# A full-height product ahead of each pair of 32-row score passes on TensorE

## Chip, cores and metric

One Trainium2 chip, one of its cores. The metric is device microseconds (us) of the whole kernel; lower is better.

## What is computed

Eight sequences of 512 tokens go through three stages. Stage 1 (the "tok" layer) has four small attentions, each with a softmax over 512 keys and a head width of 8; the four results of 64 channels are added in pairs and concatenated to 128 channels. Stage 2 adds a class token, normalises, and runs an attention with 8 heads whose weights are sigmoids, not a softmax. Stage 3 normalises and adds a mixture of 8 experts, of which each token takes two.

```python
scores = jnp.einsum('bld,bmd->blm', q, k) / scale          # stage 1, four attentions, D = 8
w = jax.nn.softmax(scores, axis=-1)
...
logits = jnp.einsum('bhid,bhjd->bhij', q + rel_content_bias, k)   # stage 2
attn = jax.nn.sigmoid(logits)
...
vals, idx = jax.lax.top_k(probs, K)                        # stage 3, K = 2 of 8 experts
h = jax.nn.relu(xf @ W1e + b1e); y = h @ W2e + b2e
```

## The kernel before

The program is one long list of steps, PLAN, made ahead of time by a planner that weaves the stages of the eight sequences (n = 0 to 7) into each other by rough lengths and due times. Every engine walks the same list and takes its own part of each step; semaphores connect the parts. So the order on every engine is fixed, and an engine that waits for one step holds up all steps behind it on that engine. While sequence n is in stage 2, sequence n+1 is in stage 1, and from n = 3 on expert tiles are woven in between.

The change lies in the step `max`, which is the first half of the softmax of stage 1. The four attentions are packed in the 128 rows (partitions) of `qs` and `kz`, 32 rows each. For each sequence there are eight `max` steps: four query tiles t of 128 tokens, and for each the attentions in pairs k = 0, 1. Here the eight `max` steps of a sequence are called its score block. One step is:

- TensorE (PE): two passes (L1201), one for each attention of the pair, each with 32 rows, 128 columns of queries and 512 keys, into two banks of the ring `W`. They read different rows of the array.
- VectorE (DVE): the negated row maximum of both banks (L966, `nm`).
- ScalarE (ACT): two exponentials with row sums (L668), in place, followed by the read of each accumulator. The last of them frees the two banks.

The ring `W` has six banks and almost all results of PE pass through it in the order of PLAN. A `max` step takes two, so three pairs fit; the fourth pair's passes wait until ACT has finished with the first. The passes are not needed again: the later step `exp` (L1215) makes the scores anew, transposed.

Behind each score block PE goes on with what the planner put there: from sequence 4 on an expert product (L1307), then stage-2 scores (L1244, `tanh`, 64 rows per head, three products for each of two heads), the products of the sigmoids with the values (L1256, `use`), a second expert product (L1312), and `shift` (L1206), which brings the maxima into the rows of the scores. ACT's copy of `shift` (L698) is the next that waits for PE. In sequence 0 there is no other work yet, and `shift` follows the block at once.

`mm` is TensorE's matmul; `start=True` overwrites what stands in the bank, and `slot(s, r)` is the bank of pass r.

Of the kernel before, what the change touches and what calls it, by code (L numbers as in the profile page):

```python
# [303 lines left out]
def slot(s, j=0):  # L304
    return W_SLOT[s] + j


def tile(t):
    return slice(t * P, (t + 1) * P)


def build(nc, A):
    with ExitStack() as ctx:
        def sb(name, shape, dt=F32):
            return ctx.enter_context(nc.sbuf_tensor(name, shape, dt))
# [24 lines left out]
        kz = sb("kz", [P, L], F32R)  # L340
        kk = sb("kk", [P, L], F32R)
        qs = sb("qs", [P, L], F32R)
# [40 lines left out]
        W = ctx.enter_context(nc.psum_tensor("W", [P, RING, L], F32))  # L383
# [55 lines left out]
        def wait(eng, s, k):  # L439

            if k > 0:
                eng.wait_ge(s, k)
# [5 lines left out]
        def wait_read(eng, s):  # L448

            wait(eng, w_read[slot(s)], W_READ[s])  # L450
# [659 lines left out]
        def _(pe):  # L1110
            mm, tr = nc.tensor.matmul, nc.tensor.transpose
# [57 lines left out]
            for s in PLAN:  # L1169
# [24 lines left out]
                elif kind == "max":  # L1194
                    t, k = divmod(i, 2)
                    if i == 0:
                        wait_read(pe, ("k", 0, n))
                        wait_read(pe, ("q", 0, n))
                    for r in range(2):
                        own = slice((2 * k + r) * ROWS, (2 * k + r + 1) * ROWS)  # L1200
                        ins = mm(W[:, slot(s, r), :], qs[own, tile(t)], kz[own, :], start=True, stop=True)  # L1201
# [6 lines left out]
                elif kind == "exp":  # L1208
                    k, t = divmod(i, LT)
# [27 lines left out]
                elif kind == "tanh":  # L1237
                    j, t = i // 8 * 2 + i % 2, i % 8 // 2
# [7 lines left out]
                elif kind == "use":  # L1246
                    k, t = divmod(i, LT)
# [6 lines left out]
                    for j in range(H // HALVES):  # L1254
                        band = slice(j * ROWS, (j + 1) * ROWS)
                        ins = mm(AC[band, :], vz[:, n % 2, t, H // HALVES * k + j, :], te[:, (4 * group + j) % TRING, :],  # L1256
                                 start=t == 0, stop=t == LT - 1)
                    ins.then_inc(te_used, 1)
                elif kind == "av":
                    k, t = divmod(i, LT)  # L1260
# [4 lines left out]
                    for r in range(2):  # L1265
                        ins = mm(Y[r * C:(r + 1) * C, :], v1[:, t * ATT + 2 * k + r, :], xe[:, (2 * pair + r) % XRING, :],  # L1266
                                 start=t == 0, stop=t == LT - 1)
# [41 lines left out]
                elif kind == "fy":  # L1309
                    wait_read(pe, ("fu", i, B))  # L1310
                    for f in range(FB):
                        ins = mm(w[:, 0:D], hs[:, i % 2, f, :], weights_of(i)[:, FW_W2 + f * P:FW_W2 + (f + 1) * P],  # L1312
                                 start=f == 0, stop=f == FB - 1)
# [51 lines left out]
```

## Time and profile before

| | |
|---|---|
| median of 3 runs | 758.26 us (758.16 to 760.88) |
| the profiled execution | 758.81 us |
| its span, first to last instruction | 756.8 us |
| mean granted TensorE clock | 0.898 of full speed |
| PE busy | 646.2 us, 85% |
| ACT busy | 447.0 us, 59% |
| DVE busy | 386.2 us, 51% |
| share of the chain that ended last | PE 65%, ACT 11%, issue 8%, DVE 8% |

PE is a matmul, PEld the load of its stationary operand, DVE is VectorE, ACT is ScalarE. A granted clock of 1.00 is 2.4 GHz and 0.50 is 1.2 GHz; a value between them is a mean over a stretch that has both. A line of a timeline gives start, duration, engine, source line, operation, what is written from what, the shape, how many instructions are merged, and in brackets how long the engine sat idle before it and who ended that. The chain of waits is read back from the last instruction, each piece to what released it.

### The profile page before, as it was taken

The numbers are of one execution on the slowest core, as the hardware profiler recorded it, in microseconds if no ns is written. First come the engines' busy times: TensorE is split into PE (matmuls) and PEld (weight loads), VectorE is DVE, ScalarE is ACT, GpSimd is POOL, SyncE is SP. The second block draws the span as 40 slices with busy tenths as digits, with TensorE's granted clock in tenths as the row PEclk, the third lists the DMA queues.
The fourth block names the chain that finished last, engine by engine and source line by source line (L and its number), as shares of the span: only waits on it lengthen the run. The fifth ranks groups of instructions, "written<-read, shape, count | busy, mean of one in ns | idle before, by whom it ended". The sixth has DMA issues, their size and how long they took to land.

```text
span 756.8 us, 12372 instructions
## 1 busy us (share of the span) xinstructions
PE 646.2 (85%) x3950; PEld 410.8 (54%) x3950; DVE 386.2 (51%) x1187; ACT 447.0 (59%) x907; POOL 169.2 (22%) x202
## 2 busy tenths in 40 slices
PE   5898898799879888998899979997999998859850
PEld 2465435443534455456446645574458667859850
DVE  4536405842674476357634764366526653633325
ACT  4525874766487558755775477657765654425530
POOL 1000000004104000421042204220333263454430
PEclk8578799799979998999799969996999999989995
DMA  9500000000000600212122312130224548876848
GB/s 250 115 2 15 0 1 1 15 1 28 15 1 26 220 15 17 87 52 83 35 68 77 95 34 62 50 117 1 73 69 131 170 137 320 292 172 231 267 137 323
DMA packets 35757, 72.00 MB, mean 95 GB/s; under 512 B 7092, under 2 KB 18910, under 8 KB 35696
## 3 DMA queue, kind: packets, MB, share of 16 engines
q1 hardware_dynamic: 29680, 60.05, 26.2%
q0 software_dynamic: 4416, 8.48, 3.3%
q10 hardware_dynamic: 1600, 2.70, 1.1%
q8 instruction: 33, 0.54, 0.3%
q14 instruction: 28, 0.23, 0.1%
HBM read 60.03 MB, written 16.42 MB: 101 GB/s over the span
## 4 chain that ended last, share of the span: by engine, by line
PE 65%; ACT 11%; issue 8%; DVE 8%; DMA 5%; POOL 3%; SPq 1%; ACTq 0%; POOLq 0%; DVEq 0%
PE W L1244 11%; ACT W L668 8%; PE W L1307 8%; PE W L1312 7%; PE AC L1256 7%; PE Y L1266 6%; PE W L1165 3%; POOL Xs L599 3%; PE W L1167 2%; PE W L1166 2%; PE W L1215 2%; PE W L1192 2%; PE W L1187 2%; PE W L1183 2%; DVE nm L966 2%
## 5 line engine op out<-in xcount | busy, mean ns | idle before, releaser
L676 ACT ACTIVATE te<-W 128x1024 f32<-128x1024 f32 x128 | 125.5, 1029 | 36.7 <-PE W L1244 36.6
L1244 PE MATMUL W<-qk 64*128 64x512 f32 x768 | 118.8, 439 | 8.7 <-issue 5.3
L636 POOL DMA_INDIRECT Z<-ys,fr x72 | 72.2, 1002 | 232.2 <-DVE ys L1095 220.9
L731 ACT ACTIVATE hs<-W,fw 128x128 f32<-128x128 f32 x260 | 74.2, 370 | 69.4 <-PE W L1307 69.2
L1244 PEld LDWEIGHTS W<-qk 64*128 64x128 f32 x768 | 72.9, 199 | 47.5 <-issue 20.6
L668 ACT ACTIVATE W<-W,nm 128x512 f32<-128x512 f32 x128 | 85.1, 686 | 9.8 <-DVE nm L966 9.6
L599 POOL DMA_INDIRECT Xs<-rows,posu x64 | 61.6, 963 | 117.9 <-DVE posu L806 100.5
L1307 PE MATMUL W<-fx,fw 128*128 128x128 f32 x520 | 75.0, 290 | 12.3 <-DVE fx L1086 6.0
L662 ACT ACTIVATE xe<-W 128x1024 f32<-128x1024 f32 x64 | 63.7, 1025 | 33.9 <-PE W L1215 33.9
L1307 PEld LDWEIGHTS W<-fx,fw 128*128 128x128 f32 x520 | 67.3, 200 | 28.8 <-issue 24.3
L966 DVE TENSOR_REDUCE nm<-W 128x2 f32<-128x1024 f32 x64 | 76.8, 1222 | 7.9 <-PE W L1201 5.0
L1093 DVE TENSOR_TENSOR ys<-W,fw 128x128 f32<-128x128 f32 x65 | 18.8, 290 | 111.3 <-PE W L1312 106.1
L1256 PE MATMUL AC<-te,vz 128*32 128x512 f32 x512 | 71.3, 630 | 2.0 <-ACT AT L687 2.0
L1312 PEld LDWEIGHTS W<-fw,hs 128*128 128x128 f32 x520 | 65.3, 196 | 14.1 <-issue 13.3
L1312 PE MATMUL W<-fw,hs 128*128 128x128 f32 x520 | 72.1, 283 | 1.0 <-ACT hs L731 1.0
L1201 PE MATMUL W<-kz,qs 32*128 32x512 f32 x128 | 40.4, 661 | 37.9 <-ACT W L668 35.8
L1266 PE MATMUL Y<-xe,v 128*64 128x512 f32 x256 | 66.0, 625 | 0.4 <-ACT xe L662 0.2
L569 POOL TENSOR_TENSOR sm<-sm,con 128x4 f32<-128x4 f32 x16 | 16.6, 1038 | 164.6 <-DVE sm L761 164.5
L1201 PEld LDWEIGHTS W<-kz,qs 32*128 32x128 f32 x128 | 16.8, 242 | 58.4 <-ACT W L668 53.0
L1029 DVE SCALAR_TENSOR_TENSOR qk<-W,bias,qk 128x512 fp32r<-128x512 f32 x32 | 23.9, 748 | 20.2 <-ACT qk L716 20.0
L993 DVE TENSOR_TENSOR x<-W,den 128x256 f32<-128x256 f32 x16 | 6.7, 421 | 52.4 <-PE W L1221 37.0
L1266 PEld LDWEIGHTS Y<-xe,v 128*64 128x64 f32 x256 | 14.6, 138 | 33.7 <-issue 19.2
(237 smaller groups left out, 962.2 us busy)
## 6 DMA issues: line engine op xcount, KB each, us to landing
fw<-fwd SPq DMA_DIRECT2D x65, 578.0 KB, 4.4
fr<-Xs SPq DMA_DIRECT2D x72, 65.0 KB, 2.0
fwd<-in_w SPq DMA_DIRECT2D x2, 2048.0 KB, 14.9
qk<-Z SPq DMA_DIRECT2D x8, 512.0 KB, 7.1
qk<-fwd SPq DMA_DIRECT2D x7, 578.0 KB, 8.3
xin<-in_xT SPq DMA_DIRECT2D x8, 256.0 KB, 2.8
out<-te ACTq DMA_DIRECT2D x8, 256.0 KB, 4.2
Z<-ys,fr POOLq DMA_INDIRECT x72, 3.0
```

The lines of the kernel that those rows point to most:

```text
L599: g.indirect_dma_start(Xs, bass.IndirectOffsetOnAxis(ap=posu[:, k, t:t + 1], axis=0), rows[:, k, t, :], None).then_inc(xs_done[n], 16)
L636: g.indirect_dma_start(Z, bass.IndirectOffsetOnAxis(ap=fr[:, i % RBUF, P:P + 1].bitcast(U32), axis=0), ys[:, i % YBUF, :], None, bounds_ch ...
L662: a.activation(xe[:, at:at + 2, :], W[:, slot(s):slot(s) + 2, :], ACT.Exp).then_inc(w_read[slot(s)], 1)
L668: ins = a.activation(W[:, slot(s, r), :], W[:, slot(s, r), :], ACT.Exp, bias=nm[:, t, c0:c0 + 1], accum_out=den[:, t, k, r:r + 1])
L676: a.activation(te[:, at:at + 2, :], W[:, slot(s):slot(s) + 2, :], ACT.Tanh, scale=0.5 * float(DK) ** -0.5).then_inc(w_read[slot(s)], 1)
L731: ins = a.activation(hs[:, i % 2, f, :], W[:, slot(s), tile(f)], ACT.Relu, bias=weights_of(i)[:, FW_B1 + f:FW_B1 + f + 1])
L966: v.tensor_reduce(nm[:, t, c0:c0 + ROWS + 1:ROWS], W[:, slot(s):slot(s) + 2, :], AX_X, ALU.max, negate=True).then_inc(max_ready, 1)
L1244: ins = mm(W[:, slot(s, r), :], kp[head, j, tile(t)], qp[head, j, :], start=part == 0, stop=part == 2)
L1256: ins = mm(AC[band, :], vz[:, n % 2, t, H // HALVES * k + j, :], te[:, (4 * group + j) % TRING, :], start=t == 0, stop=t == LT - 1)
L1266: ins = mm(Y[r * C:(r + 1) * C, :], v1[:, t * ATT + 2 * k + r, :], xe[:, (2 * pair + r) % XRING, :], start=t == 0, stop=t == LT - 1)
L1307: ins = mm(w[:, tile(f)], weights_of(i)[:, f * P:(f + 1) * P], fx[:, i % 2, :], start=True, stop=True)
L1312: ins = mm(w[:, 0:D], hs[:, i % 2, f, :], weights_of(i)[:, FW_W2 + f * P:FW_W2 + (f + 1) * P], start=f == 0, stop=f == FB - 1)
```

## The change

Ahead of the two passes of every `max` step PE makes one more product: all 128 rows of `qs` for the same query tile against all 128 rows of `kz`, into the bank of the first pass. The first pass, with `start=True`, overwrites it. Nothing reads it and it signals nothing. There are 8 sequences x 8 steps = 64 of them, and nothing else differs; lines behind it move by one.

```diff
                     if i == 0:
                         wait_read(pe, ("k", 0, n))
                         wait_read(pe, ("q", 0, n))
+                    mm(W[:, slot(s, 0), :], qs[:, tile(t)], kz[:, :], start=True, stop=True)
                     for r in range(2):
                         own = slice((2 * k + r) * ROWS, (2 * k + r + 1) * ROWS)
                         ins = mm(W[:, slot(s, r), :], qs[own, tile(t)], kz[own, :], start=True, stop=True)
```

On PE, the score block of sequence 6 and what follows it stood before as:

```order
L1201 MATMUL W<-kz,qs 128x512 x16
L1307 MATMUL W<-fx,fw 128x128 x4
L1244 MATMUL W<-qk 128x512 x12
L1256 MATMUL AC<-te,vz 32x512 x4
L1312 MATMUL W<-fw,hs 128x128 x4
L1206 MATMUL W<-con,nm 128x128 x4
```

and the end of it stands now, with the new product at L1199, as:

```order
L1199 MATMUL W<-kz,qs 128x512
L1202 MATMUL W<-kz,qs 128x512 x2
L1199 MATMUL W<-kz,qs 128x512
L1202 MATMUL W<-kz,qs 128x512 x2
L1308 MATMUL W<-fx,fw 128x128 x4
L1245 MATMUL W<-qk 128x512 x12
```

The sixteen passes in a row have become eight groups of three; everything behind them keeps its order.

On PE at the start of the program (sequence 0) the block stands directly ahead of `shift`, before:

```order
L1192 MATMUL W<-wv,xin 128x256 x4
L1201 MATMUL W<-kz,qs 128x512 x16
L1206 MATMUL W<-con,nm 128x128 x4
L1118 MATMUL AC<-con,te 128x64 x8
L1121 MATMUL Y<-biasT,te 128x1 x8
```

and now (its end):

```order
L1199 MATMUL W<-kz,qs 128x512
L1202 MATMUL W<-kz,qs 128x512 x2
L1207 MATMUL W<-con,nm 128x128 x4
L1118 MATMUL AC<-con,te 128x64 x8
L1121 MATMUL Y<-biasT,te 128x1 x8
```

Here, too, only the new products have come in between. The rows of the other engines are the same.

## Rows read from the trace of the kernel before

**Rows 1.** The page: busy time; granted clock in 40 slices; costliest groups, the maxima's row.

```profile
PE 646.2 (85%) x3950; PEld 410.8 (54%) x3950; DVE 386.2 (51%) x1187; ACT 447.0 (59%) x907; POOL 169.2 (22%) x202
...
PEclk8578799799979998999799969996999999989995
...
L966 DVE TENSOR_REDUCE nm<-W 128x2 f32<-128x1024 f32 x64 | 76.8, 1222 | 7.9 <-PE W L1201 5.0
```

**Rows 2.** The chain of waits at sequence 6's block: start us, us, what.

```profile
434.52 8.14 ACT W L668 x24
...
442.70 2.07 PE W L1307 x8
```

**Rows 3.** Busy time by stretch, two blocks and the work right behind.

```profile
core 0: us, PE busy (x) PEld busy (x) DVE busy (x) ACT busy (x) POOL busy (x), PEclk, DMA share, GB/s
...
80.90:86.50 5.60, 5.56 (x23) 2.76 (x24) 0.99 (x2) 4.44 (x10) 0.00 (x0) 0.50 0.00 0
...
432.60:442.70 10.10, 5.08 (x17) 2.09 (x16) 9.33 (x13) 8.77 (x27) 0.00 (x0) 0.60 0.01 2
442.70:448.40 5.70, 5.70 (x26) 3.79 (x28) 3.31 (x14) 5.43 (x14) 0.00 (x0) 0.50 0.00 0
```

**Rows 4.** The timeline of PE at sequence 6's block.

```profile
430.02 1.66 PE L1244 MATMUL W<-qk 64*128 64x512 f32 x12
...
432.60 1.12 PE L1201 MATMUL W<-kz,qs 32*128 32x512 f32 x6
436.11 0.79 PE L1201 MATMUL W<-kz,qs 32*128 32x512 f32 x2 [2.39 <-ACT W L668]
...
442.70 2.07 PE L1307 MATMUL W<-fx,fw 128*128 128x128 f32 x8 [0.45 <-ACT W L668]
444.71 2.93 PE L1244 MATMUL W<-qk 64*128 64x512 f32 x12
```

**Rows 5.** The timeline of DVE and ACT around the same block.

```profile
433.16 0.19 DVE L773 TENSOR_TENSOR rt<-rt,sm 128x32 f32<-128x32 f32 x1
...
436.94 5.24 DVE L966 TENSOR_REDUCE nm<-W 128x2 f32<-128x1024 f32 x4 [0.19 <-PE W L1201]
...
438.51 0.68 ACT L668 ACTIVATE W<-W,nm 128x512 f32<-128x512 f32 x1
...
451.02 0.59 ACT L698 CAST trnd<-W 128x512 fp32r<-128x512 f32 x1 [2.31 <-PE W L1206]
```

**Rows 6.** The chain of waits, products of 128 rows x 512 at either clock.

```profile
58.46 0.43 PE W L1166
...
64.12 0.23 PE W L1167
```

**Rows 7.** Timelines at the blocks of sequences 0, 1 and 2.

```profile
23.00 2.04 PE L1206 MATMUL W<-con,nm 128*128 128x128 f32 x8 [1.63 <-DVE nm L970]
...
25.08 0.58 ACT L698 CAST trnd<-W 128x512 fp32r<-128x512 f32 x1 [0.64 <-PE W L1206]
...
71.45 5.95 DVE L966 TENSOR_REDUCE nm<-W 128x2 f32<-128x1024 f32 x5 [0.99 <-PE W L1201]
...
139.35 1.23 DVE L966 TENSOR_REDUCE nm<-W 128x2 f32<-128x1024 f32 x1 [1.53 <-PE W L1201]
```

**Rows 8.** Groups by line on ACT, the copy of `shift`: busy us, mean ns, idle before.

```profile
L698 ACT CAST trnd<-W 128x512 fp32r<-128x512 f32 x8 | 4.7, 589 | 12.0 <-PE W L1206 12.0
```

**Rows 9.** Busy time by stretch, away from the score blocks.

```profile
42.20:45.50 3.30, 3.23 (x40) 2.64 (x41) 0.23 (x2) 0.60 (x2) 0.00 (x0) 1.00 0.01 2
45.70:53.40 7.70, 7.70 (x37) 7.37 (x35) 4.90 (x19) 0.00 (x0) 1.64 (x2) 0.50 0.00 1
...
188.90:192.40 3.50, 2.14 (x20) 0.58 (x12) 1.70 (x6) 1.50 (x3) 0.74 (x2) 1.00 0.02 5
```

**Rows 10.** The timeline, weight loads in and behind the block of sequence 6.

```profile
436.08 0.31 PEld L1201 LDWEIGHTS W<-kz,qs 32*128 32x128 f32 x2 [2.67 <-ACT W L668]
...
450.82 0.19 PEld L1166 LDWEIGHTS W<-xl,wqh 128*128 128x128 f32 x1
```

## Prediction

> **What bounds the kernel now.** I read the page first. PE is busy 85% of the span, and the row of the granted clock dips again and again [rows 1]. The dips are not spread out: of the eight score blocks each one has a stretch at 1.2 GHz in it or behind it, and apart from the set-up at the start and the last 90 us there is no other. So I read one block closely, that of sequence 6, in the chain of waits, then in the timeline, then in stretches with their clock.
>
> Inside the block ACT is the bound. The chain runs for 8.14 us through ACT's exponentials, 24 instructions for six pairs, which is 1.36 us a pair [rows 2]. PE needs 0.79 us of that for the two passes at the low clock and is idle for the rest [rows 4]; DVE needs 1.22 us [rows 1]. Behind the block PE is the bound: 5.70 us busy out of 5.70 at a clock of 0.50 [rows 3], and ACT then waits 2.31 us for PE's `shift` [rows 5]. The reader is to see that the clock costs nothing where it is lost, in the block, and something where it has not yet come back. The same 12 products of `tanh` take 2.93 us there and took 1.66 us ahead of the block [rows 4].
>
> **What one added product costs.** The trace has products of the same size, 128 rows by 512. In a row of them each moves the chain on by 0.43 us at the low clock and by 0.23 us at the high one [rows 6]. So 64 of them are at most 64 x 0.43 = 27.5 us of PE time, and none of it need be on the path. Whether it is depends on the slack in the block. The fourth pair's passes end at 436.11 + 0.79 = 436.90; DVE's first maximum behind that starts at 436.94 and takes 1.22, to 438.16; ACT, which comes from the pairs ahead, starts on this pair at 438.51 [rows 1, 4, 5]. The slack is 0.35 us. At the high clock 0.23 fits. At the low clock 0.43 is over by 0.08, once for each turn of the three pairs that the ring holds; there are two such turns in a block (pairs 4 and 7), so 0.16 us at the most.
>
> The start of a block is a second place. In sequence 6 the first maximum cannot start before DVE has finished a small routing operation at 433.16 + 0.19 = 433.35 [rows 5], and the first passes, started at 432.60, took about 0.5, so 0.23 more just fits; I charge nothing there, and 0.23 if that cover is gone. In sequences 1 and 2 DVE waits for the passes themselves, 0.99 and 1.53 us [rows 7], so the first product's 0.23 is exposed: 0.2 and, with the logits standing between its first pairs, 0.3. In sequence 0 nothing lies behind the block but `shift`, which waits 1.63 us for the maxima [rows 7]; there the last product's 0.43 is on the path, with 0.16 for the turns: 0.6.
>
> Sum of costs: 0.6 + 0.2 + 0.3, and of the turns in the seven other blocks about one each at the low clock, 7 x 0.08 = 0.6: **1.7 us**. The bounds are 0 (everything behind ACT) and 27.5 (nothing). I take the low end, since ACT's pace is seen in every block. Banks, semaphores and DMAs are not touched: the product goes into a bank that the step holds anyway, and the other engines' instructions are the same.
>
> **What it may give.** The only thing it can give is clock. The trace does not show a block with full-height products in it, so I bound it from both sides. At the upper end the clock never falls in the blocks, and all that ACT waits for `shift` goes: 12.0 us in seven waits [rows 8], less 0.64 in sequence 0 [rows 7], whose low clock has set-up products of one column behind it in any case. That is 11.4 us in six blocks, 1.9 each; what PE would gain beyond it runs into ACT's own queue. At the lower end the clock does what it does now: 0.
>
> Which of the two is nearer? PE's busy time in a pair would go at the high clock from 0.50 to 0.73 us of 1.34. A stretch with 2.14 of 3.50 us busy kept the clock at 1.00 [rows 9], the block with 5.08 of 10.10 lost it [rows 3]; the changed block lies between. But busy time alone does not tell: 3.23 us of 3.30 with products of one column was followed by 7.70 of 7.70 at 0.50 [rows 9]. And the wait of 2.39 us behind the first three pairs [rows 4] stays, shortened only by the three new products. So I expect the clock to fall as before, perhaps a little later, which is worth nothing in a stretch that ACT bounds. What should change is the return. Before each return PE worked without a gap (5.56 of 5.60, 5.70 of 5.70) [rows 3]; the low clock makes each added product 0.43 long, so a pair fills some 1.22 of 1.34 us in place of 0.79, and the gapless stretch begins one to three pairs sooner. If the clock is back for the `tanh` products, 2.93 becomes 1.66 and 1.3 us are gained, which is under the 1.9 that ACT allows. I take this for three of the six blocks, as the one-column products above show that a full timeline is not enough: **3.9 us**.
>
> **The sum.** 758.8 (the profiled execution, 756.8 of span and 2.0 around it) + 1.7 - 3.9 = 756.6. The median of the runs shown is 0.55 under that execution, so **756.1 us**.
>
> **Rivals.** First, the clock holds through the blocks. For it speaks that a full-height product works on four times the rows of one pass and that a stretch with 61% of busy time kept it [rows 9]; against it the 2.39 us wait and that ACT's pace leaves PE idle for nearly half of each pair. Price: -11.4 + 1.1 (no turns are over at the high clock) = 748.5 for the execution, 748 at the median.
>
> Second, nothing happens to the clock that helps. The products fall into idle time, the clock comes back when it does now, and what stays is the 1.7 us, or 2.2 with every turn at the low clock: 760 at the median. For it speaks that the passes are gated by ACT at both ends; against it that idle time at the low clock shrinks to a tenth.
>
> Third, slower: the weight loads. Now two loads for a pair take 0.31 us [rows 10] and run into the passes. If the passes' load had to wait for the full-height product, which occupies all rows, a pair would come 0.43 + 0.31 = 0.74 us later and overrun the slack by 0.39 in each turn: 16 turns x 0.39 = 6.2, + 0.74 in sequence 0 and 0.5 at the starts, 7.4 in all, 766 with the clock as it is. It decides from an added time of about 0.52 us a pair, where 16 x (0.52 - 0.35) + 0.52 + 0.5 = 3.7. Against it: products of 128 rows in a row advance by 0.23 [rows 6] though each has its own load of 0.19 over all rows [rows 10], so there the load does run beside the product ahead.
>
> The Trainium skill bears on this third rival ("TensorE: Matmul & The Clock Gate", section "Part 3: Packing small matmuls — row/col tiling"): it says that a weight load overlaps a running matmul only when the row groups differ, which would make the third rival the likeliest and the time 766. The rows of products over all 128 rows do not agree with it as it stands there, and so it keeps the small chance below.
>
> **Chances.** Forecast 0.40, clock holds 0.24, nothing gained 0.25, loads exposed 0.11. The forecast's own range is 753 to 758.5 (one to five blocks that gain). A measurement of this kernel can tell about 0.5%, 3.8 us, from no change, so faster means under 754.5 and slower over 762. Faster: 0.24 and 0.12 of the forecast's 0.40, in all 0.36. Same: 0.28 + 0.25 = 0.53. Slower: 0.11. The range takes in the holding clock and the rival without gain, and leaves out the exposed loads: 746.5 to 761.5.
>
> **What would show it.** In the changed trace the chain should still run through ACT's exponentials in each block at 1.36 us a pair, with the slack ahead of ACT's start near zero at the low clock. The clock in the block should still fall; the stretch at 0.50 behind it should be shorter in some blocks, and there `tanh` should take 1.7 and not 2.9 us and ACT's wait for `shift` under 1 us. If the clock stays at 1.00 all through, the first rival is right; if the wait for `shift` stays at 12.0 in sum, the second; if ACT waits for the maxima between pairs by 0.3 us and more, the third. The forecast is wrong, too, if something behind the block, an expert tile that waits for its rows, is late next and takes the gain back.

## The result and the profile after

The changed kernel takes 765.05 us in the median (11 runs, 759.83 to 769.83); the kernel before, on the same chip, 758.1 us (11 runs, 754.34 to 760.88). The ratio is 1.010 (95% interval 1.0078 to 1.0123): slower by 1%, some 7 us. The prediction of 756.1 us with a range to 761.5 was wrong, in sign too.

The page of the changed kernel: busy time of the engines, granted clock in 40 slices, shares of the chain, and the costliest groups of the score block (busy us, mean ns | idle before, who ended it). L1199 is the added product, L1202 the passes.

```profile
PE 684.0 (89%) x4014; PEld 427.9 (56%) x4014; DVE 386.9 (50%) x1187; ACT 450.1 (59%) x907; POOL 169.2 (22%) x202
...
PEclk8568799799969998998799979997999999889995
...
PE 70%; issue 8%; DVE 8%; DMA 6%; ACT 4%; POOL 3%; SPq 0%; ACTq 0%; POOLq 0%; DVEq 0%
...
L668 ACT ACTIVATE W<-W,nm 128x512 f32<-128x512 f32 x128 | 84.4, 661 | 15.4 <-DVE nm L966 15.2
...
L966 DVE TENSOR_REDUCE nm<-W 128x2 f32<-128x1024 f32 x64 | 77.1, 1224 | 17.3 <-PE W L1202 16.6
...
L1199 PE MATMUL W<-kz,qs 128*128 128x512 f32 x64 | 42.2, 659 | 11.0 <-ACT W L668 10.1
L1202 PE MATMUL W<-kz,qs 32*128 32x512 f32 x128 | 43.3, 673 | 0.0
```

PE's share of the chain went from 65% to 70%, ACT's from 11% to 4%: the score blocks changed hands. VectorE now idles 17.3 us ahead of its maxima, nearly all of it waiting for the passes; it was 7.9 [rows 1]. The exponentials wait 15.4 us for the maxima (9.8 before). The mean clock is what it was, 0.899 against 0.898.

The chain of waits through the block of sequence 6 (start us, us, what) shows where it changes hands:

```profile
438.67 2.79 ACT W L668 x8
441.47 0.14 issue
441.60 0.77 PE W L1199
442.37 0.72 PE W L1202 x2
443.09 0.72 PE W L1199
443.82 0.72 PE W L1202
444.54 0.73 PE W L1199
445.26 0.72 PE W L1202
```

Before, 8.14 us in a row were ACT's [rows 2]. Now ACT has 2.79 us, and then the chain runs through PE alone: 0.72 us for a full-height product, 0.72 for the two passes, again and again. That is 1.45 us a pair, more than ACT's 1.36.

The timeline of the block, PE and its weight loads (PEld), shows why each piece is 0.72 long (start, duration, engine, line, ..., shape, count, idle before):

```profile
436.46 0.48 PE L1199 MATMUL W<-kz,qs 128*128 128x512 f32 x1
436.87 0.50 PE L1202 MATMUL W<-kz,qs 32*128 32x512 f32 x2
437.30 0.50 PE L1199 MATMUL W<-kz,qs 128*128 128x512 f32 x1
...
441.60 0.77 PE L1199 MATMUL W<-kz,qs 128*128 128x512 f32 x1 [0.45 <-ACT W L668]
442.30 0.29 PEld L1202 LDWEIGHTS W<-kz,qs 32*128 32x128 f32 x2 [0.44 <-issue]
442.30 0.79 PE L1202 MATMUL W<-kz,qs 32*128 32x512 f32 x2
443.02 0.29 PEld L1199 LDWEIGHTS W<-kz,qs 128*128 128x128 f32 x1 [0.44 <-ACT W L668]
443.02 0.80 PE L1199 MATMUL W<-kz,qs 128*128 128x512 f32 x1
443.75 0.79 PE L1202 MATMUL W<-kz,qs 32*128 32x512 f32 x2
```

The load for the passes starts at 442.30, 0.70 us after the product ahead of it began (441.60) and 0.07 before that ends. The load for the next full-height product starts at 443.02, 0.72 behind the passes and again 0.07 before they end (442.30 + 0.79 = 443.09). Neither load starts before the work of the other height ahead of it is nearly through. Step to step it is 0.42 us at the high clock (436.46, 436.87, 437.30) and 0.72 at the low one, where [rows 6] had 0.23 and 0.43.

ACT in the same block, the first exponential of the last four pairs, and then the copy of `shift`:

```profile
444.40 0.66 ACT L668 ACTIVATE W<-W,nm 128x512 f32<-128x512 f32 x1 [0.26 <-DVE nm L966]
...
445.84 0.66 ACT L668 ACTIVATE W<-W,nm 128x512 f32<-128x512 f32 x1
...
447.29 0.66 ACT L668 ACTIVATE W<-W,nm 128x512 f32<-128x512 f32 x1
...
449.08 0.66 ACT L668 ACTIVATE W<-W,nm 128x512 f32<-128x512 f32 x1 [0.34 <-DVE nm L966]
...
455.16 0.59 ACT L698 CAST trnd<-W 128x512 fp32r<-128x512 f32 x1 [1.78 <-PE W L1207]
```

ACT keeps PE's pace: 1.44 and 1.45 us a pair. It waits 0.26 us ahead of the fifth pair and 0.34 ahead of the eighth, and from its first exponential until it goes on to other work the block takes 11.75 us in place of 10.82 (438.67 to 450.42; before, 434.52 to 445.34). The `shift` wait behind it is 1.78 us and was 2.31 [rows 5]. Measured in the same way, from the first exponential to the end of the last, the eight blocks add up to 94.5 us in this execution and 94.1 in a second one (e8), and to 87.1 and 86.9 in two of the kernel before (its profile and e10): some 7.3 us more.

The 0.34 us ahead of the eighth pair has a cause that is not PE's alone. Three small routing operations of VectorE (L779 to L781) stand there ahead of the last maximum. In the trace of before, they left ACT no slack at all:

```profile
442.51 0.19 DVE L781 TENSOR_TENSOR pr<-pr,sm 128x32 f32<-128x32 f32 x1
...
442.74 1.23 DVE L966 TENSOR_REDUCE nm<-W 128x2 f32<-128x1024 f32 x1
...
444.00 0.66 ACT L668 ACTIVATE W<-W,nm 128x512 f32<-128x512 f32 x1
```

The last maximum ends at 442.74 + 1.23 = 443.97, and ACT starts on it at 444.00 without having been idle. The seventh maximum ends at 442.18 (436.94 + 5.24 [rows 5]), 0.30 us ahead of ACT's start on it at 442.48. But the routing operations and the last maximum follow it without a gap, so that whatever the seventh comes later, ACT waits ahead of the eighth. In the changed kernel it waits 0.34 or 0.35 us there in each of sequences 3 to 7; before, in none of them.

Stretches of the same block (as in [rows 3]; the number behind POOL is the granted clock):

```profile
439.10:441.40 2.30, 0.89 (x3) 0.37 (x3) 2.01 (x3) 2.30 (x9) 0.00 (x0) 1.00 0.00 0
441.40:443.00 1.60, 1.40 (x3) 0.57 (x3) 1.02 (x1) 1.60 (x6) 0.00 (x0) 0.55 0.00 0
443.00:447.40 4.40, 4.40 (x11) 1.71 (x10) 3.79 (x5) 4.14 (x13) 0.00 (x0) 0.50 0.00 0
```

The clock holds through the wait behind the third pair, where before it had fallen (a clock of 0.67 from 434.00 to 436.10). It falls at about 441.5, with the fifth pair, and from there PE has no gap left at all: 4.40 busy of 4.40.

**Where the 7 us are.** The copy of `shift` ends each block's work. Its start, from the timelines of three executions in which the block of that sequence and all ahead have the added product (the changed kernel, its repetition e8, and the kernel of run e13), and of three in which they don't (before, its repetition e10, and e12):

| sequence | 0 | 1 | 2 | 3 | 4 | 5 | 6 |
|---|---|---|---|---|---|---|---|
| without, mean us | 24.7 | 85.4 | 153.7 | 222.6 | 292.7 | 370.6 | 448.8 |
| with, mean us | 25.6 | 87.8 | 156.6 | 227.2 | 297.6 | 376.3 | 454.8 |
| later by | 0.9 | 2.4 | 2.9 | 4.6 | 4.9 | 5.7 | 6.0 |

So the copies are later by 6.0 us in the mean by sequence 6. The spans of these six executions differ by more than the medians do, by 9.9 us in the mean (764.7 against 754.8), so these 6.0 can't be set against the 7 as a share. The step in sequence 1 is the least certain: from copy 0 to copy 1 the three executions without the product took 59.8, 60.2 and 62.2 us. What lies behind the last block took 226.9 to 229.7 us in four of these executions and 231.0 and 233.8 in the two of the changed kernel; e12 and e13 were made for that.

### The profile page after: what moved, and what is told of

It is laid out like the page before. It is cut to its first block, busy times and chain, and to the rows that moved or that the text cites. A ratio compares the mean times of both kernels' runs of the same rounds, so it can differ in the third digit from the quotient of the medians.

```text
span 767.5 us, 12500 instructions
## 1 busy us (share of the span) xinstructions
PE 684.0 (89%) x4014; PEld 427.9 (56%) x4014; DVE 386.9 (50%) x1187; ACT 450.1 (59%) x907; POOL 169.2 (22%) x202
## 4 chain that ended last, share of the span: by engine, by line
PE 70%; issue 8%; DVE 8%; DMA 6%; ACT 4%; POOL 3%; SPq 0%; ACTq 0%; POOLq 0%; DVEq 0%
PE W L1245 11%; PE W L1308 7%; PE W L1313 7%; PE AC L1257 6%; PE Y L1267 6%; PE W L1199 4%; PE W L1202 4%; PE W L1165 3%; POOL Xs L599 3%; PE W L1167 2%; PE W L1166 2%; PE W L1216 2%; ACT W L668 2%; PE W L1192 2%; PE W L1187 2%
## 5 line engine op out<-in xcount | busy, mean ns | idle before, releaser
L668 ACT ACTIVATE W<-W,nm 128x512 f32<-128x512 f32 x128 | 84.4, 661 | 15.4 <-DVE nm L966 15.2
L1308 PE MATMUL W<-fx,fw 128*128 128x128 f32 x520 | 77.4, 296 | 14.5 <-issue 6.5
L1308 PEld LDWEIGHTS W<-fx,fw 128*128 128x128 f32 x520 | 69.9, 207 | 30.2 <-issue 26.6
L966 DVE TENSOR_REDUCE nm<-W 128x2 f32<-128x1024 f32 x64 | 77.1, 1224 | 17.3 <-PE W L1202 16.6
L1257 PE MATMUL AC<-te,vz 128*32 128x512 f32 x512 | 69.4, 614 | 2.0 <-ACT AT L687 2.0
L1199 PE MATMUL W<-kz,qs 128*128 128x512 f32 x64 | 42.2, 659 | 11.0 <-ACT W L668 10.1
L1202 PE MATMUL W<-kz,qs 32*128 32x512 f32 x128 | 43.3, 673 | 0.0
L1199 PEld LDWEIGHTS W<-kz,qs 128*128 128x128 f32 x64 | 15.7, 246 | 32.2 <-ACT W L668 26.2
```

Source lines behind the costliest of these rows:

```text
L668: ins = a.activation(W[:, slot(s, r), :], W[:, slot(s, r), :], ACT.Exp, bias=nm[:, t, c0:c0 + 1], accum_out=den[:, t, k, r:r + 1])
L966: v.tensor_reduce(nm[:, t, c0:c0 + ROWS + 1:ROWS], W[:, slot(s):slot(s) + 2, :], AX_X, ALU.max, negate=True).then_inc(max_ready, 1)
L1199: mm(W[:, slot(s, 0), :], qs[:, tile(t)], kz[:, :], start=True, stop=True)
L1308: ins = mm(w[:, tile(f)], weights_of(i)[:, f * P:(f + 1) * P], fx[:, i % 2, :], start=True, stop=True)
```

## The experiments

Theory A: a product of another row height than the one ahead (128 behind 32, 32 behind 128) can't be prepared beside it; the change of height is what costs. Theory B: streaming 512 more columns costs, whatever their height. None of the kernels leaves out a part of the computation.

**e1, the added product on the first pass's own 32 rows.** It has the same 512 columns and no change of height.

```diff
-mm(W[:, slot(s, 0), :], qs[:, tile(t)], kz[:, :], start=True, stop=True)
+first = slice(2 * k * ROWS, (2 * k + 1) * ROWS)
+mm(W[:, slot(s, 0), :], qs[first, tile(t)], kz[first, :], start=True, stop=True)
```

> In place of the product over 128 rows, one more 32-row product on the same rows as the first pass (overwritten as well). Theory A (a change of row height between products keeps the weight load and the product behind it from running beside the one ahead, 0.72 us from start to start at the low clock): no change of height, so an added product costs at most 0.43 us at the low clock, the pairs run at ACT's 1.34 to 1.36 us, time 756 to 761. Theory B (what costs is the streaming of 512 more columns per pair, of whatever height): pairs at 1.45 us at the low clock and a time like the changed kernel's, 763 to 767.

759.47 us against 755.88, ratio 1.0052 (1.0027 to 1.0078): half of the loss. In the block, PE at the low clock (L1200 the added product, L1203 the passes):

```profile
439.58 0.76 PE L1200 MATMUL W<-kz,qs 32*128 32x512 f32 x1 [0.15 <-ACT W L668]
439.59 1.18 PE L1203 MATMUL W<-kz,qs 32*128 32x512 f32 x2
```

The second pass, which is on other rows, starts 0.01 us behind the added product, the first pass, on the same rows, 0.56 behind it, and the pair takes 1.18 us, not 1.45. That fits under ACT's 1.36, so ACT keeps its pace; but the pair's maxima come 0.39 later than before (1.18 against 0.79), just over the slack of 0.35. The small overrun does not explain the loss by itself. The block of sequence 6 takes 11.30 us (436.65 to 447.95) in place of 10.82, and 0.34 of these 0.48 stand ahead of the eighth pair, where the routing operations leave no slack:

```profile
446.61 0.66 ACT L668 ACTIVATE W<-W,nm 128x512 f32<-128x512 f32 x1 [0.34 <-DVE nm L966]
```

Theory B has a part, then: columns on the same rows do cost. The other half needs the change of height.

**e2, the full-height product ahead of every other pair** (`if k == 0:` ahead of it).

> The product over 128 rows only ahead of every second pair (k = 0), 32 in place of 64. Theory A and theory B alike: pairs of 1.45 us alternate with pairs that PE could do in 0.8 us, so over two pairs ACT's 1.34 sets the pace again and most of the cost in the blocks goes, 758 to 762. If the cost is one per product and not a matter of pace: half of the 7 us, 761 to 762, with waits of ACT for the maxima in every second pair.

760.71 us, ratio 1.0085 (1.0041 to 1.0129). Half of the products cost more than half of the loss by the middle value, but the interval reaches from less than half to more than all, so this says little by itself. The exponentials wait 15.5 us, as much as with all 64: one disturbed pair in each two is enough to delay ACT (0.26 us at the fifth pair and 0.34 at the eighth in sequence 6, as in the changed kernel).

**e3, all at full height.** VectorE copies each attention's rows of `qs` into a tile `qz` that is zero elsewhere, and passes and added product all use 128 rows; zeros add nothing to the sums.

```diff
+for a in range(ATT):
+    rows_a = slice(a * ROWS, (a + 1) * ROWS)
+    ins = v.tensor_copy(qz[rows_a, a, :], qs[rows_a, :].bitcast(F32))
...
-ins = mm(W[:, slot(s, r), :], qs[own, tile(t)], kz[own, :], start=True, stop=True)
+ins = mm(W[:, slot(s, r), :], qz[:, 2 * k + r, tile(t)], kz[:, :], start=True, stop=True)
```

> The two passes of each pair run over all 128 rows too, on copies of qs that are zero outside their own 32 rows (four copies more per sequence on DVE), and the product over 128 rows stays ahead of them: three products of 512 columns per pair, all of one height. Theory A: start to start 0.23 us at the high clock and 0.43 at the low one, so a pair takes PE 0.7 or 1.3 us and ACT sets the pace of 1.34. Theory B: the same three streams, 1.45 us or more at the low clock. On the clock: if it depends on how many rows the products use, it holds in the blocks and ACT's wait for shift falls from 12.0 to under 4 us, time 748 to 756 with 2 us for the copies at the start; if not, 758 to 763.

767.92 us, ratio 1.0167 (1.0128 to 1.0206), slower still. But the blocks themselves did what theory A says: products of equal height advance by 0.23 us at the high clock, the mean clock is 0.948, and ACT's wait for `shift` fell from 12.0 us to 3.7. What ate it are, most likely, the four copies, 0.42 us each, ahead of every block's first pass: the exponentials waited 18.2 us for the maxima in place of 9.8. That is argued and not shown by this run; e5 and e14 place the copies elsewhere.

**e4, two full-height products behind each pair from the third on, into a bank that nothing waits for** (`for _ in range(2 * (i >= 2)): mm(Y[:], ...)`).

> Two products over 128 rows per pair, but behind the pair instead of ahead of it, from the third pair on, and into the bank Y, which nothing uses then, so that no pair waits for a free bank before them. Theory A: the switches fall into PE's idle time; the pair behind starts when ACT frees its bank, and if the clock holds a pair takes PE 0.43 + 0.43 + 0.23 = 1.1 us of 1.34: time 748 to 757. If the clock falls all the same, a pair takes 0.72 + 0.72 + 0.43 = 1.9 us, above ACT's pace, and the time is 768 to 775.

770.72 us, ratio 1.0212 (1.0174 to 1.0249). The added products (L1206) and the passes at the low clock:

```profile
446.96 0.79 PE L1203 MATMUL W<-kz,qs 32*128 32x512 f32 x2
447.69 1.22 PE L1206 MATMUL Y<-kz,qs 128*128 128x512 f32 x2
448.84 0.79 PE L1203 MATMUL W<-kz,qs 32*128 32x512 f32 x2
```

447.69 less 446.96 is 0.73 for the passes, as in the changed kernel; the two full-height products behind take 1.15, which is that 0.72 and one 0.43 of [rows 6]. A pair takes 1.88 us. The clock fell all the same. Nor is a shared bank needed for the long step: these products go to `Y` and the passes to `W`, and from the passes to the product behind them it still takes 0.73 us.

**e5, as e3, but the copies made later and sequence 0 left as it was.**

> As the run with all products at full height, but sequence 0 keeps its plain 32-row passes, and the four copies of qs stand behind the copies of the values on DVE, where it idled. Theory A (a change of row height holds the array back; products of one height follow each other in 0.23 or 0.43 us): no such change inside the blocks of sequences 1 to 7, three products a pair at 0.7 us, the clock holds in most of them, ACT's wait for shift falls from 12.0 to about 4 us, and without the earlier delay of the copies the time is 750 to 757. Theory B (streaming of more columns costs, at whatever height): a pair costs as much as in the changed kernel, 762 to 767.

757.92 us against 756.1, ratio 1.0006 (0.9985 to 1.0027): with 56 products and 28 copies more than before, no loss that can be told. (It differs from e3 in two things, the copies and sequence 0, so it does not part them.) The gain of the clock is in it too, so the ratio alone doesn't refute theory B; but a loss of 1% is gone although nearly as many columns are streamed. The wait for `shift` is 4.3 us and the clock 0.947. The copies still stand ahead of VectorE's copy of an expert's rows:

```profile
428.77 1.70 DVE L969 CAST qz<-qs 32x512 fp32r<-32x512 f32 x4
430.50 0.29 DVE L1095 COPY fx<-W 128x128 f32<-128x128 f32 x1
```

**e6, as e5, without the added product:** full-height passes alone.

> The same without the extra product: two passes over 128 rows per pair. If the clock is held by the number of products, it falls in the blocks as before the change and ACT's wait for shift is 10 to 12 us, time 756 to 762; if rows in use suffice, as in the run with the extra product, 750 to 757. Theory A expects 0.23 or 0.43 us from product to product in either case.

759.34 us, ratio 1.0038 (1.0016 to 1.0061). The clock falls in the blocks again (mean 0.915), and the wait for `shift` is 9.2 us. Among full-height passes the added product does no harm, then, and by the middle values it pays for itself: without it 1.0038, with it 1.0006, though the intervals overlap.

**e7, a product of 64 rows on the two attentions that the pair doesn't use,** into another bank, ahead of every other pair. It shares no row with the passes.

```diff
+if k == 0:
+    mm(Y[:], qs[2 * ROWS:P, tile(t)], kz[2 * ROWS:P, :], start=True, stop=True)
```

> Ahead of every second pair (k = 0, rows 0 to 63) one product over the 64 other rows (64 to 127), into the idle bank Y. Theory A, in the form that the height of the rows decides: the passes start 0.40 us or more behind it at the high clock and about 0.7 at the low one, though they share no row with it. Rival form, that shared rows decide (the weight load waits only for rows in use): they start within 0.15 us.

760.57 us in one execution (before: 756.1 in the median). At the low clock:

```profile
442.65 0.76 PE L1202 MATMUL Y<-kz,qs 64*128 64x512 f32 x1 [0.55 <-ACT W L668]
...
443.34 0.29 PEld L1205 LDWEIGHTS W<-kz,qs 32*128 32x128 f32 x2 [0.44 <-issue]
443.34 0.79 PE L1205 MATMUL W<-kz,qs 32*128 32x512 f32 x2
```

Again the passes' load starts only 0.69 us behind the product's start, though it goes to other rows. It isn't the shared rows that keep the load back; it is the other height.

**e8 and e10, the changed kernel and the kernel before once more,** for the table above.

> The changed kernel once more, for the stretch behind the last score block. If the change costs something there, it is again about 234 us from the last copy of shift to the end (227.4 in the kernel before, 233.8 in the changed one's first profile); if that stretch only varies from execution to execution, it lies between 223 and 234 and the copies of shift stand again 4 to 4.5 us later than before.

> The kernel before once more, for the stretch behind the last score block: 223 to 234 us if it varies from execution to execution (227.4 in the first profile), and the copies of shift within 0.7 us of the first profile's places (87.3, 155.9, 224.9, 294.5, 372.7, 451.0, 529.4).

766.63 and 754.61 us. The exponentials' wait was 15.3 and 9.5 us, that for `shift` 10.0 and 11.0: the first difference repeats, the second shrinks from 3.1 to 1.0.

**e9, one height behind the third pair.** The first three pairs are plain; six full-height products fill the wait behind them (2.39 us in [rows 4]); the five pairs that follow have three full-height products each.

> A version without a change of row height where it hurts: in sequences 1 to 7 the first three pairs are plain 32-row passes; behind them, in the 2.4 us in which PE waits for ACT, six products over 128 rows go into the idle bank Y; the five pairs behind those are three full-height products each. The copies for them stand where DVE waited for the logits. Theory A (the height of the rows holds PE back, and the clock is worth ACT's wait for shift): the starts of the blocks cost nothing more, the clock holds in nearly all blocks, ACT's wait for shift falls from 12.0 to under 3 us, and the time is 744 to 752. If the gain at the ends of the blocks is given back further on, where PE and the expert tiles set the pace: 753 to 757.

765.03 us, ratio 1.0097 (1.0061 to 1.0132). The copies fell right ahead of the first maximum, and there they delayed VectorE by their 1.71 us at the start of the blocks of sequences 3 to 7 (ACT's first wait is 2.65 us there in four blocks and 2.85 in one, in place of 0.91 and 1.10); the exponentials waited 25.0 us. A fault of the experiment; e14 is the same with the copies elsewhere.

**e11, the added product over 256 keys in place of 512.**

> The product over 128 rows against 256 of the 512 keys. Theory A: the part of its cost that is its columns halves, 0.11 us at the high clock and 0.21 at the low one, and the rest stays: the passes start about 0.32 or 0.50 us behind it in place of 0.42 or 0.70, and the step from the passes to the next product stays at 0.42 or 0.72. Theory B (streaming alone): 0.11 or 0.21 us.

762.2 us in one execution (before: 757.18 in the median). At the low clock:

```profile
440.85 0.55 PE L1199 MATMUL W<-kz,qs 128*128 128x256 f32 x1
441.33 0.79 PE L1202 MATMUL W<-kz,qs 32*128 32x512 f32 x2
```

From product to pass 0.48 us, 0.70 with 512 keys. The 256 columns less save 0.22; if 512 then stand for 0.43, as in [rows 6], 0.27 remain that no column explains. By these steps a pair takes 0.48 + 0.72 = 1.20 us: under ACT's 1.36, but 0.41 more than the 0.79 before and so over the slack of 0.35. ACT no longer waits ahead of the fifth pair, but 0.34 us ahead of the eighth. Whether the loss is smaller than the changed kernel's, one execution (5.0 us over the median of before) can't say.

**e12 and e13, the product in the last block alone, and in all but the last** (`if n == B - 1:`, `if n < B - 1:`).

> The added product stands ahead of the pairs of sequence 7 alone, 8 of the 64. Theory A (a change of row height costs 0.2 to 0.3 us a product; only the blocks lose, some 0.6 us each): before + 0.6 us, a ratio of 1.001, not to be told from 1. Theory C (the profiles of the changed kernel are also 3 to 6 us longer behind the last block, and that comes from the products of the last block): before + 3 to 5 us, 1.004 to 1.007. Either way the copy of `shift` in sequence 7 starts 0.5 to 1.0 us later after the block's first pass than before.

> The added product in sequences 0 to 6, 56 of the 64. Theory A: what the changed kernel loses in the blocks less one block: 1.007 to 1.009, before + 5 to 7 us, if what stands behind the last block is only spread between executions. Theory C (the loss behind the last block comes from that block): 1.004 to 1.006, before + 3.5 to 4.5 us. If this and the run with the last block alone add up to the changed kernel's 1.010, the loss is a sum of blocks, whatever each costs.

1.0012 (0.9997 to 1.0027) and 1.0077 (1.0051 to 1.0103). Together 0.9%, the changed kernel's 1.0% within their intervals, and the last block has no large share. So the longer stretch behind the last block in the changed kernel's two executions (theory C) is not shown to come from that block's products; e13, which has 56 of the 64, took 229.7 there. The loss is a sum over the blocks.

**e14, as e9, with the copies placed where VectorE idles** ahead of the logits.

```diff
+    lg = ("logits", 0, m - 2)
+    copies[lg if lg in at and at[("v", 1, m)] < at[lg] < at[("max", EARLY, m)] else ("max", 0, m)] = m
...
+plain = n == 0 or i < EARLY
...
+if not plain:
+    mm(W[:, slot(s, 0), :], qs[:, tile(t)], kz[:, :], start=True, stop=True)
...
+if n > 0 and i == EARLY - 1:
+    wait(pe, e_read, 2 * n)
+    for _ in range(BRIDGE):
+        mm(Y[:], qs[:, tile(t)], kz[:, :], start=True, stop=True)
```

(`EARLY` is 3, `BRIDGE` is 6.)

> As the version of one height with three plain pairs ahead and six products in the wait, but with the four copies of VectorE (0.42 us each) put ahead of the logits of an earlier sequence, where VectorE idles some 2 us. Theory A: the clock stays up in most blocks behind the third pair (mean clock 0.94 or more), the copies delay nothing, and 5 to 8 us of the wait for `shift` go: 748 to 754 us, a ratio of 0.990 to 0.997. Theory B (512 more columns cost, whatever the height): 1.005 or more. If the copies still delay the block's start: 1.000 to 1.008.

751.45 us against 756.3, ratio 0.9949 (0.993 to 0.9969): faster than both kernels. The page's clock, the waits of ACT for the maxima and for `shift`, the block of sequence 6 in the timeline and its stretch:

```profile
PEclk8589999899999999999999999999999999989995
...
L672 ACT ACTIVATE W<-W,nm 128x512 f32<-128x512 f32 x128 | 85.2, 688 | 12.9 <-DVE nm L986 12.2
```

```profile
L702 ACT CAST trnd<-W 128x512 fp32r<-128x512 f32 x8 | 4.8, 595 | 4.3 <-PE W L1238 4.3
```

```profile
430.93 0.19 PEld L1223 LDWEIGHTS W<-kz,qs 128*128 128x128 f32 x1 [1.07 <-ACT W L672]
430.96 0.47 PE L1223 MATMUL W<-kz,qs 128*128 128x512 f32 x1 [0.67 <-ACT W L672]
431.04 0.42 PEld L1229 LDWEIGHTS W<-kz,qz 128*128 128x128 f32 x2
431.27 0.62 PE L1229 MATMUL W<-kz,qz 128*128 128x512 f32 x2
```

```profile
430.20:437.60 7.40, 4.76 (x16) 2.42 (x15) 6.65 (x9) 7.40 (x23) 0.00 (x0) 1.00 0.00 0
```

The second product's load begins at 431.04, 0.08 us after the first product does: it runs beside it. Three full-height products take 0.93 us (430.96 to 431.89). The clock is 1.00 through the block, ACT is busy 7.40 of 7.40, and `shift` costs 4.3 us of waiting in place of 12.0. Of these 7.7 us the longer wait for the maxima takes back 3.1 (12.9 against 9.8); what is left is 4.6. The medians differ by 4.9, but these waits come from one execution of each kernel, 747.48 and 758.81 us, which differ by 11.3, so the agreement is no proof. No run has the full-height passes and the added products without the six products in the wait and with the copies in this place, so what each of them brings is not parted either.

## Why the prediction was wrong

**What bounds the kernel: right for before,** and the block's bound is where the change struck: ACT had 0.35 us of slack in a turn.

**The cost of an added product: the step that failed.** I priced it by [rows 6], 0.43 and 0.23 us, a product of 128 rows behind another of 128 rows. The added one stands behind a pass of 32 rows and ahead of another. There it took 0.72 us at the low clock, and the pair went from 0.79 us of PE to 1.45: the added product cost 0.66, not 0.43. At the high clock a pair went from 0.37 (1.12 for three pairs in [rows 4]) to 0.85. The right row lay in the trace of before, in the timeline of PE behind the `shift` of sequence 6. Two passes of 32 rows (L1215), then products of 128 (L1165 to L1167):

```profile
455.96 0.50 PE L1215 MATMUL W<-qs,kz 32*128 32x512 f32 x2
456.39 0.50 PE L1165 MATMUL W<-xh,wqh 128*128 128x512 f32 x1
456.73 0.39 PE L1166 MATMUL W<-xl,wqh 128*128 128x512 f32 x1
456.96 0.39 PE L1167 MATMUL W<-xh,wql 128*128 128x512 f32 x1
```

The clock is high here. The first product of 128 rows comes 0.43 us behind the passes and is followed by the second after 0.34; from the second to the third it is 0.23, the pace that I took. The step from one height to the other costs about 0.2 us, and it could be read.

**The turns.** I charged an overrun of 0.08 us twice a block at most. With 0.66 the slack is overrun by 0.31, and more than that: the pair's 1.45 us is over ACT's 1.36, so that at the low clock PE sets the pace from the fifth pair on, and every pair loses, not every turn. Seven blocks were to cost 0.6 us for the turns; the eight blocks became longer by some 7.3.

The slack itself was right for the pair where I read it, the fourth, and missing at the eighth: there the routing operations leave none, and I put that at nothing without having looked. So a price near mine would not have saved the forecast. e1 adds 0.39 us to a pair, less than my 0.43, and lost 0.5%, where I had 1.7 us of cost and more than that of gain.

**The starts and sequence 0.** I charged 0.6 for sequence 0; the copy of `shift` came 0.9 later there. In sequence 6, where I charged nothing, the first maximum waited for the passes: it started at 437.41, 0.32 us behind the start of VectorE's last routing operation (437.09), where before it started 0.10 behind it (433.26 against 433.16). Small misses of the same kind.

**The gain.** The clock fell as before, a little later, as forecast. It came back within the work behind the block: in sequence 6 the low stretch lasted from 441.6 to 451.8 (10.2 us), and before from 434.7 to 448.4 (13.7). But it began later and overlapped the `tanh` products nearly as much, 2.74 us against the 2.93 of [rows 4]. ACT's wait for `shift` fell from 12.0 to 8.9 us (10.0 in e8, against 11.0 in e10), by 3.1 or by 1.0. I had counted 3.9 there as a gain, and what came was none: ACT arrived later by more than that. In sequence 6 the wait is shorter by 0.53 and the block longer by 0.93.

**The rivals.** The clock did not hold. "Nothing happens" was off by the same price of a product. The third rival, slower with the loads exposed, was right in effect: it priced a pair 0.74 later (0.66 measured) and the kernel at 766 (765.05), and its sign, waits of ACT between pairs of 0.3 us and more, is in the trace in part (0.34 at the eighth pair, where e1 has it without any change of height, and 0.26 at the fifth). Its sum is partly luck: it went by turns, and the loss came by pairs. I gave it 0.11, because products of 128 rows in a row do overlap their loads [rows 10]. That row was true and did not apply: the kernel would not have products of 128 rows in a row.

The mechanism is narrower than the rival had it. The Trainium skill ("TensorE: Matmul & The Clock Gate", "Part 3: Packing small matmuls — row/col tiling") says that a load overlaps a running matmul only when the row groups differ. Runs here differ from it both ways: e14 loads all 128 rows beside a product over the same rows (0.08 us behind its start), and in e7 a load to other rows, but of another height, waits 0.69 us. (The same section also names loads into a background weight buffer as going ahead, which would fit e14 but not e7.) Another page of the Trainium skill ("TensorEngine Tiling (Array Packing)", "Key Properties") states that a change of the tiling mode, not merely of the tile, drains TensorE. The rows agree with that one: 0.42 us a step at the high clock with such a change, 0.23 without. Had I weighed it, it would have made the third rival the likeliest. The price itself is in the row above.

**What stays open.** How the longer blocks become the 7 us of the medians is not followed to the end of the program: the profiled executions spread by some us behind the last block. The step of 1.5 us in sequence 1 is no larger than what two executions of the kernel before differ by there. e1 shows that about half of the loss comes without any change of height, from 512 more columns on rows in use; how the two add up in the blocks was not taken apart further.

## What to carry to other kernels

Price an added matmul from a row where it stands between the same neighbours, in height and not only in size: the price of a product in a row of its like is that of the row, not of the product. Where idle time of an engine is to be filled, work out the new step time against the bound's pace at the lower clock, since that is where the filler is longest, and read the slack at every step of a repeated block: one step with other work in it may have none. And filler that is meant to hold the clock should have the shape of the work beside it: with one height and six products in the wait the same idea brought 0.5%, where with two heights it cost 1%.

## What the runs showed of the hardware

- A step between products of 512 columns with the row height changed (32 and 128, or 64 and 32 on other rows) took 0.42 us at the high clock and 0.69 to 0.73 at the low one; between products of 128 rows it was 0.23 and 0.43. The weight load then starts only when the product ahead is nearly through (0.07 us before its end).
- Loads over all 128 rows do run beside a product over the same 128 rows (e14: 0.08 us behind its start).
- Products of 32 rows on different rows run side by side: in e1 the pass on other rows started 0.01 us behind the added product; the pass on the same rows started 0.56 us behind it. The three took 1.18 us at the low clock.
- The clock fell with 32-row passes and a full-height product to each pair (mean 0.899), and with two of them (e4: 0.904); with three full-height products to each pair and the wait filled it stayed at 1.00 through the block of sequence 6 (e14: mean 0.956).
